# A power of 64 columns on GpSimd in place of thirteen vector steps, and finer steps around it

## The chip, the cores and the metric

The kernel runs on one core of a Trainium2 chip. TensorE multiplies (PE in the views; PEld is its loading of weights), the vector engine is DVE, the scalar engine ACT, GpSimd POOL; SP starts the transfers. The metric is the device time of one execution in microseconds, as the median of several runs.

## The reference, cut to what matters

A decoder layer (L0) runs over 16 sequences of 64 tokens of 256 features, and its result goes through an RWKV block (L1). Everything is fp32.

```
# L0: 16 heads of 16
x = h + attention(layernorm(h))             # own keys, a mask
x = x + attention(layernorm(x), encoder)    # keys and values of the encoder
x = x + gelu(layernorm(x) @ w1 + b1) @ w2 + b2          # 256 -> 1024 -> 256
# L1: 32 heads of 8
xa = _ln(x); sx = previous token of xa - xa
xm = xa + sx * (maa_stack + low-rank mixes)             # five inputs: k, w, v, r, g
w = exp(-exp(time_decay + tanh(xw @ td_w1) @ td_w2));  r, k, v, g = products of xm
s = k_t v_t^T + w_t * s;   out_t = r_t . (u * k_t v_t^T + s)     # over the tokens
og = out by heads;  m = og.mean;  va = ((og - m) ** 2).mean
og = (og - m) / sqrt(va + 1e-5) * gn_w + gn_b           # the group norm
x1 = x + og * g @ Wo.T
xc = _ln(x1); sx2 = previous token of xc - xc
kk = square(relu((xc + sx2 * ffn_maa_k) @ Wfk.T));  rr = sigmoid((xc + sx2 * ffn_maa_r) @ Wfr.T)
return x1 + rr * (kk @ Wfv.T)
```

## The kernel before, in words

The 1024 tokens are cut into four groups (n = 0 to 3) of four sequences, 256 tokens, as two tiles of 128 tokens or two halves of 128 features. A step has a name, an index i and a group n: `mlp_up.2.3` is the third quarter of the MLP's first product of the last group. The table ORDER (line 75) lists for each engine which steps it issues, one after the other; for TensorE it also says which of the eight PSUM banks a step writes. An engine issues its steps in that order whatever is ready, and waits on semaphores: a step that waits holds all that stand behind it on its engine. Steps of neighbouring groups are woven into each other; at the end only the last group is left.

The steps that matter here, as they are before:

- Group norm. TensorE sums the scan's products (`wkv_sum`, `wkv_bonus`), ACT copies them (`heads_out`), TensorE turns them to tokens and takes the mean away (`heads_turn`, written as y_norm in the views since the tiles share memory), ACT squares (`square`, writes xr). The vector engine sums by head (`head_sums`, line 1146: 64 columns, 32 heads of two token tiles), and finds the reciprocal root by thirteen instructions on 128x64 (`newton`, lines 1154 to 1168): one for the variance, three for a first guess from the number's bits, three rounds of three. Each waits for the one before. `head_norm` (line 1176) multiplies, TensorE turns back (`y_turn`), ACT scales (`y_out`), the vector engine gates (`gated`), TensorE multiplies by Wo (`wkv_out`), and `wkv_residual` gives x1.
- Layer norms: `norm_stats` is statistics (line 979), their gathering (982) and the variance (987 or 991) in one step, with `link` between them: the vector engine waits until its own last instruction has finished. GpSimd raises the variance to the power -1/2 (`rsqrt`, lines 1237 and 1242, 2 columns), `norm` (1006) applies it. Linked in the same way are `shifting` (row maximum, line 1024, and subtraction, 1025), `attended_norm` (reciprocals, 1035, and products, 1038, writing o_tok) and `shift` (the difference of neighbours, 1067, and the interpolations, 1057).
- The MLP: `mlp_up` in four quarters, `gelu` for each, and `mlp_down` as one step of 16 products that waits for all four.
- The FFN: `shift.1` ends with four interpolations, two for the key's input xk and two for the gate's input xr; both products (`ffn_key`, `ffn_gate`) wait for all four. ACT then applies ReLU and squares, `ffn_value` multiplies, `finish` stores.

`link`, and what a linked step looks like:

```
def link(ins):
    chain[0] += 1
    ins.then_inc(s_chain_v, 1)
    dve.wait_ge(s_chain_v, chain[0])
```

Of the kernel before, what the change touches and what calls it, by code (L numbers as in the profile page):

```python
# [19 lines left out]
T = GB * SEQ  # L20
# [8 lines left out]
NEWTON = 13  # L29
# [27 lines left out]
for _name, _n in VECTORS:  # L57
# [28 lines left out]
    query.0.2:3 attention_out.1.1:4 lora_in.0.0:2 key.0.2:4 mix.0.0:2056 norm_turn.2.1:1 decay_in.0.0:0 kvr.0.0:5 kvr.1.0:6
    decay_out.0.0:0 spread.0.0:65 spread.1.0:32 kvr.2.0:6 spread.2.0:45 value.0.2:6 mlp_up.0.1:2 spread.3.0:41 bonus.0.0:3
    wkv_sum.0.0:0 mlp_up.1.1:2 wkv_sum.1.0 mlp_up.2.1:2 mlp_up.3.1:1 mix.4.0:6 wkv_sum.2.0 wkv_sum.3.0 wkv_bonus.0.0
    heads_turn.0.0:6 scores.0.2:2034 scores_rest.0.2 gate_in.0.0:5 key.1.2:1 y_turn.0.0:7 mlp_down.0.1:6 wkv_out.0.0:4
    probs_turn.0.2:3 probs_turn.1.2:7 probs_turn.2.2:5 probs_turn.3.2:4 weigh.0.2:31 weigh.1.2 weigh.2.2 weigh.3.2  # L90
    norm_turn.4.0:4 value.1.2:6 attended_turn.0.2:1 norm_turn.3.1:3 attention_out.0.2:4 norm_turn.0.3:3 ffn_key.0.0:6
    ffn_gate.0.0:4 lora_in.0.1:6 norm_turn.1.2:4 mix.0.1:1570 query.1.2:6 ffn_value.0.0:1 scores.1.2:6754 scores_rest.1.2
    kvr.0.1:1 kvr.1.1:7 decay_in.0.1:4 decay_out.0.1:5 spread.0.1:41 mix.4.1:5 spread.1.1:70 probs_turn.4.2:6
    probs_turn.5.2:4 probs_turn.6.2:3 kvr.2.1:2 spread.2.1:61 probs_turn.7.2:0 weigh.4.2:36 weigh.5.2 weigh.6.2 weigh.7.2
    spread.3.1:04 attended_turn.1.2:3 bonus.0.1:6 attention_out.1.2:1 key.0.3:3 query.0.3:1 value.0.3:5 wkv_sum.0.1:0
    wkv_sum.1.1 norm_turn.2.2:7 wkv_sum.2.1 mlp_up.0.2:2 gate_in.0.1:6 wkv_sum.3.1 wkv_bonus.0.1 mlp_up.1.2:1
    heads_turn.0.1:0 mlp_up.2.2:2 scores.0.3:1354 scores_rest.0.3 mlp_up.3.2:2 y_turn.0.1:7 mlp_down.0.2:2 wkv_out.0.1:4
    probs_turn.0.3:6 probs_turn.1.3:5 key.1.3:7 probs_turn.2.3:5 weigh.0.3:46 probs_turn.3.3:2 norm_turn.4.1:5 weigh.1.3
    value.1.3:2 weigh.2.3 weigh.3.3 ffn_key.0.1:5 attended_turn.0.3:6 norm_turn.3.2:4 ffn_gate.0.1:3 attention_out.0.3:4
    lora_in.0.2:7 ffn_value.0.1:4 mix.0.2:7561 norm_turn.1.3:0 query.1.3:7 scores.1.3:1605 scores_rest.1.3 decay_in.0.2:7  # L100
    kvr.0.2:1 kvr.1.2:5 decay_out.0.2:2 spread.0.2:57 probs_turn.4.3:1 probs_turn.5.3:0 kvr.2.2:6 spread.1.2:25 weigh.4.3:71
    probs_turn.6.3:3 weigh.5.3 probs_turn.7.3:3 weigh.6.3 weigh.7.3 spread.2.2:35 bonus.0.2:2 mix.4.2:1 attended_turn.1.3:7
    wkv_sum.0.2:0 attention_out.1.3:6 spread.3.2:17 gate_in.0.2:6 wkv_sum.1.2 norm_turn.2.3:1 mlp_up.0.3:5 mlp_up.1.3:1
    mlp_up.2.3:7 wkv_sum.2.2 wkv_sum.3.2 wkv_bonus.0.2 mlp_up.3.3:4 heads_turn.0.2:0 mlp_down.0.3:2 y_turn.0.2:0
    wkv_out.0.2:0 norm_turn.4.2:2 norm_turn.3.3:2 ffn_key.0.2:0 lora_in.0.3:2 mix.0.3:6471 ffn_gate.0.2:0 decay_in.0.3:4
    kvr.0.3:7 kvr.1.3:1 decay_out.0.3:4 spread.0.3:10 spread.1.3:76 spread.2.3:25 mix.4.3:0 kvr.2.3:7 bonus.0.3:6
    spread.3.3:27 wkv_sum.0.3:5 ffn_value.0.2:2 wkv_sum.1.3 wkv_sum.2.3 wkv_sum.3.3 wkv_bonus.0.3 heads_turn.0.3:2
    gate_in.0.3:0 y_turn.0.3:5 wkv_out.0.3:5 norm_turn.4.3:5 ffn_key.0.3:5 ffn_gate.0.3:0 ffn_value.0.3:5""",
    "act": """
    normed.0.0 key_out.0.0 query_out.0.0 normed.0.1 probs_exp.0.0 value_out.0.0 probs_out.0.0 state_in.0.0 probs_exp.1.0  # L110
    key_out.0.1 probs_exp.2.0 probs_out.1.0 probs_exp.3.0 value_out.1.0 probs_out.2.0 probs_out.3.0 query_out.0.1
    attended.0.0 key_out.1.0 probs_exp.0.1 normed.1.0 probs_exp.1.1 probs_out.0.1 query_out.1.0 probs_exp.2.1 probs_out.1.1
    value_out.0.1 probs_out.2.1 probs_exp.3.1 probs_exp.4.0 probs_out.3.1 probs_exp.5.0 probs_out.4.0 probs_exp.6.0
    probs_out.5.0 probs_out.6.0 attended.0.1 probs_exp.7.0 state_in.1.0 probs_out.7.0 key_out.1.1 attended.1.0 normed.1.1
    query_out.1.1 normed.2.0 value_out.1.1 probs_exp.4.1 gelu.0.0 gelu.1.0 gelu.2.0 probs_out.4.1 gelu.3.0 state_in.2.0
    probs_exp.5.1 probs_exp.6.1 probs_exp.7.1 probs_out.5.1 probs_out.6.1 probs_out.7.1 normed.0.2 normed.3.0 attended.1.1
    lora_out.0.0 kvr_out.0.0 decay_tanh.0.0 kvr_out.1.0 query_out.0.2 decay_exp.0.0 state_in.3.0 key_out.0.2 kvr_out.2.0
    normed.2.1 gelu.0.1 state_in.0.1 value_out.0.2 gelu.1.1 heads_out.0.0 gelu.2.1 square.0.0 gelu.3.1 gate_tanh.0.0
    key_out.1.2 y_out.0.0 probs_exp.0.2 probs_exp.1.2 probs_exp.2.2 probs_exp.3.2 probs_out.0.2 probs_out.1.2 state_in.1.1
    probs_out.2.2 probs_out.3.2 normed.4.0 attended.0.2 normed.3.1 value_out.1.2 ffn_square.0.0 ffn_tanh.0.0 state_in.2.1  # L120
    lora_out.0.1 normed.1.2 query_out.1.2 kvr_out.0.1 decay_tanh.0.1 probs_exp.4.2 kvr_out.1.1 decay_exp.0.1 probs_exp.5.2
    state_in.3.1 normed.0.3 probs_exp.6.2 probs_out.4.2 kvr_out.2.1 probs_out.5.2 probs_exp.7.2 probs_out.6.2 probs_out.7.2
# [84 lines left out]
def build(nc, x, ctxT, s0, state01, self_mask, cross_mask, weights, vectors, rows, consts, out):  # L207
    with ExitStack() as ctx:
# [541 lines left out]
        def _(act):  # L750
# [11 lines left out]
            def normed(i, n):  # L762
# [15 lines left out]
                else:  # L778
# [4 lines left out]
                    if i == 4 and n:  # L783
                        act.wait_ge(s_shift2, n)
# [577 lines left out]
```

## Time and profile before

| | us |
|---|---|
| runs | 386.55, 390.06, 390.23 (median 390.06) |
| profiled execution, its own time | 386.82 |
| its span, first to last instruction | 384.8 |
| TensorE busy | 319.1 (83%) |
| vector engine busy | 265.1 (69%) |
| ACT, GpSimd busy | 156.3 (41%), 110.9 (29%) |
| mean granted TensorE clock | 0.950 |

One execution was recorded; a row of the timeline has its start, its length, its engine and line, and in brackets the idle time before it with what ended it. `x8` on TensorE counts records: an fp32 product is two of them. A clock of 1.00 is the 2.4 GHz level, 0.50 the 1.2 GHz level.

### The profile page before, as it was taken

The numbers are of one execution on the slowest core, as the hardware profiler recorded it, in microseconds if no ns is written. First come the engines' busy times: TensorE is split into PE (matmuls) and PEld (weight loads), VectorE is DVE, ScalarE is ACT, GpSimd is POOL, SyncE is SP. The second block draws the span as 40 slices with busy tenths as digits, with TensorE's granted clock in tenths as the row PEclk, the third lists the DMA queues.
The fourth block names the chain that finished last, engine by engine and source line by source line (L and its number), as shares of the span: only waits on it lengthen the run. The fifth ranks groups of instructions, "written<-read, shape, count | busy, mean of one in ns | idle before, by whom it ended". The sixth has DMA issues, their size and how long they took to land. (4 is left out here: it accounts for less than half of the span.)

```text
span 384.8 us, 6254 instructions
## 1 busy us (share of the span) xinstructions
PE 319.1 (83%) x2376; PEld 232.9 (61%) x2376; DVE 265.1 (69%) x540; ACT 156.3 (41%) x325; POOL 110.9 (29%) x105
## 2 busy tenths in 40 slices
PE   2799697899979989999998999989989468877425
PEld 1677485677755568776675788666557345433314
DVE  4084885456639979959997697569895453597451
ACT  1457466374245255543508443537052122501111
POOL 4073642162171015148230161194200004001000
PEclk9999999899999999999999999999999959969758
DMA  6777010000000000001000000000000000000000
GB/s 203 225 282 268 25 32 0 2 3 0 2 0 1 0 2 3 0 2 57 0 2 0 2 0 3 1 2 2 0 2 28 0 0 2 0 0 27 3 0 27
DMA packets 6221, 11.57 MB, mean 30 GB/s; under 512 B 1840, under 2 KB 5168, under 8 KB 5680
## 3 DMA queue, kind: packets, MB, share of 16 engines
q1 hardware_dynamic: 6192, 11.18, 8.8%
q8 instruction: 19, 0.31, 0.4%
q14 instruction: 10, 0.08, 0.1%
HBM read 10.13 MB, written 1.05 MB: 29 GB/s over the span
## 5 line engine op out<-in xcount | busy, mean ns | idle before, releaser
L493 PE MATMUL bank<-hT,W 128*128 128x256 f32 x224 | 55.1, 395 | 5.4 <-ACT hT L775 4.3
L493 PEld LDWEIGHTS bank<-hT,W 128*128 128x128 f32 x224 | 43.0, 197 | 16.7 <-ACT hT L775 7.1
L1275 POOL TENSOR_TENSOR xm<-xm,xe 128x512 f32<-128x512 f32 x20 | 23.7, 1205 | 59.1 <-DVE xm L1091 59.1
L1125 DVE TENSOR_TENSOR_SCAN wkv<-dec,wkv 128x512 f32<-128x512 f32 x32 | 38.3, 1215 | 0.0
L1261 POOL TENSOR_TENSOR probs<-probs,mask1b 128x512 f32<-128x512 f32 x16 | 22.5, 1431 | 50.0 <-DVE probs L1018 50.0
L493 PE MATMUL bank<-xm,W 128*128 128x256 f32 (+1 forms) x144 | 34.8, 387 | 2.5 <-POOL xm L1275 1.9
L493 PEld LDWEIGHTS bank<-xm,W 128*128 128x128 f32 (+1 forms) x144 | 25.1, 184 | 11.0 <-POOL xm L1275 4.0
L825 ACT ACTIVATE probs<-probs 128x512 f32<-128x512 f32 x32 | 20.0, 629 | 24.8 <-DVE probs L1025 24.7
L1025 DVE TENSOR_TENSOR probs<-probs,row_max 128x512 f32<-128x512 f32 x32 | 29.2, 914 | 1.1
L1018 DVE TENSOR_TENSOR probs<-bank,mask 128x512 f32<-128x512 f32 x32 | 20.5, 683 | 13.1 <-PE bank L493 10.2
L1115 DVE TENSOR_TENSOR wkv<-bank,kT 128x504 f32<-128x504 f32 x32 | 20.7, 669 | 12.7 <-PE bank L493 6.5
L500 PE MATMUL bank<-C,xn 128*128 128x128 f32 x80 | 14.6, 314 | 17.8 <-DVE xn L1006 17.6
L493 PE MATMUL bank<-W,hidden 128*128 128x256 f32 x128 | 28.5, 381 | 0.1
L1024 DVE TENSOR_REDUCE row_max<-probs 128x8 f32<-128x512 f32 x32 | 21.7, 677 | 7.7 <-POOL probs L1261 7.7
L1261 POOL TENSOR_TENSOR probs<-probs,mask2b 128x512 f32<-128x512 f32 x16 | 21.8, 1381 | 16.5 <-DVE probs L1018 16.4
L493 PEld LDWEIGHTS bank<-W,hidden 128*128 128x128 f32 x128 | 24.0, 190 | 3.5 <-ACT hidden L846 0.4
L1091 DVE SCALAR_TENSOR_TENSOR xm<-bank,V,sx 128x256 f32<-128x256 f32 x40 | 16.4, 475 | 11.5 <-PE bank L493 11.5
L500 PEld LDWEIGHTS bank<-C,xn 128*128 128x128 f32 x80 | 9.9, 156 | 23.6 <-DVE xn L1006 15.1
L1237 POOL TENSOR_TENSOR rstd<-var_eps,minus_half 128x2 f32<-128x2 f32 x8 | 5.6, 696 | 59.7 <-DVE var_eps L987 59.7
L775 ACT ACTIVATE hT<-bank,V 128x256 f32<-128x256 f32 x24 | 12.2, 561 | 23.9 <-PE bank L500 23.8
L1242 POOL TENSOR_TENSOR rstd<-var_eps,minus_half 128x2 f32<-128x2 f32 x12 | 9.3, 777 | 42.7 <-DVE var_eps L991 42.4
L830 ACT ACTIVATE probs<-bank 128x512 f32<-128x512 f32 x32 | 18.5, 596 | 6.6 <-PE bank L580 6.4
(120 smaller groups left out, 607.6 us busy)
## 6 DMA issues: line engine op xcount, KB each, us to landing
W<-weights_dram SPq DMA_DIRECT2D x1, 2048.0 KB, 7.5
W<-weights_dram SPq DMA_DIRECT2D x2, 1024.0 KB, 4.9
W<-weights_dram SPq DMA_DIRECT2D x1, 1280.0 KB, 7.4
x_in<-x_in_dram SPq DMA_DIRECT2D x4, 256.0 KB, 4.0
ctx_in<-ctxT_dram SPq DMA_DIRECT2D x4, 256.0 KB, 4.5
out_dram<-result SPq DMA_DIRECT2D x4, 256.0 KB, 2.2
W<-weights_dram SPq DMA_DIRECT2D x1, 768.0 KB, 6.2
W<-weights_dram SPq DMA_DIRECT2D x1, 480.0 KB, 3.4
```

Of the source, the lines that this page charges most:

```text
L493: return nc.tensor.matmul(o, lhsT, rhs, start=start, stop=stop, **kw)
L500: last = nc.tensor.transpose(ps[:, h, t * P:(t + 1) * P], src[:, t, h * P:(h + 1) * P], ident)
L825: A(probs[:, n % 2, i % RG], probs[:, n % 2, i % RG], ACT.Exp).then_inc(s_exped[n % 2], 1)
L830: A(probs[:, n % 2, i % RG].rearrange("p c k -> p (c k)"), bank(f"probsT{i}", n), ACT.Copy).then_inc(s_pt_ev[n % 2], 1)
L1018: v.tensor_tensor(pr, ps, mask_of(a, n, mask1, mask2), ALU.mult).then_inc(s_masked[n % 2], 1)
L1024: link(v.tensor_reduce(row_max[:, n % 2, r, :], probs[:, n % 2, r], AX_X, ALU.max))
L1025: v.tensor_tensor(probs[:, n % 2, r], probs[:, n % 2, r], row_max[:, n % 2, r, :].unsqueeze(2).broadcast_to([P, 8, SEQ]), ALU.subtract).th ...
L1091: last = v.scalar_tensor_tensor(xm[:, f, h, :], ps[:, h, :], vec("maa_stack", 2 * f + h), sx[:, h, :], ALU.add, ALU.mult)
L1115: v.tensor_tensor(wkv[:, j, :, 1:], vb[:, :, 0:SEQ - 1], tokens(kT[:, :, :])[:, :, 0:SEQ - 1], ALU.mult).then_inc(s_kv, 1)
L1125: v.tensor_tensor_scan(line, dec[:, :, :].rearrange("p c t -> p (c t)"), line, 0.0, ALU.mult, ALU.add).then_inc(s_scanned, 1)
L1261: g.tensor_tensor(pr, pr, mask_of(a, n, mask1b, mask2b), ALU.add).then_inc(s_biased[n % 2], 1)
L1275: g.tensor_tensor(tokens(xm[:, f]), tokens(xm[:, f]), xe[:, 0, :, 1:], ALU.add).then_inc(s_mix_done, 1)
```

## The change

1. The thirteen steps `newton` become `head_var` on the vector engine (one instruction, variance plus epsilon) and `head_rsqrt` on GpSimd (one power of 64 columns). `head_norm` waits for it.
2. `link` is gone. What it joined are steps of their own, which wait on semaphores of their own, so that others can stand between: `norm_stats`, `norm_moments`, `norm_var`; `row_maxima`, `shifting`; `weight_sums`, `attended_norm`; `shift`, `lerp_in`, `lerp_key`, `lerp_gate`.
3. `mlp_down` is four steps, each of which waits for its quarter of `gelu` and adds to the same bank; `gelu` of the next group waits for the quarter that it overwrites.
4. `ffn_key` waits for the key's input alone, `ffn_gate` for the gate's. In the last group the key's product goes to two banks, ReLU is applied to each half on ACT, the square is taken by the vector engine, and `ffn_value` starts with the first half.
5. ORDER is new for every engine.

The diff without ORDER, cut to its core:

```
-            def mlp_down(_, n):
-                until(s_gelu[n % 2], 4 * (n // 2) + 4)
-                tokens_out(claim("mlp_down", n), "w2", hidden, 0, F1 // P).then_inc(s_w2_mm[n % 2], 1)
+            def mlp_down(m, n):
+                until(s_gelu[n % 2], 4 * (n // 2) + m + 1)
+                if m == 0:
+                    claim("mlp_down", n)
+                ps = banks[BANKS["mlp_down", n][0]].rearrange("p (t d) -> p t d", t=TT)
+                for t in range(TT):
+                    for k in range(HALF * m, HALF * (m + 1)):
+                        last = mm(ps[:, t, :], hidden[:, k, t * P:(t + 1) * P], w("w2", k, 0, E), t == k == 0, k == F1 // P - 1,
+                                  skip_group_check=True)
+                last.then_inc(s_w2_mm[n % 2], 1)
...
             def ffn_key(_, n):
-                until(s_shift2, n + 1)
+                until(s_key_in, n + 1)
                 features_out(claim("ffn_key", n), "Wfk", 0, xk).then_inc(s_fk_mm, 1)
 
+            def ffn_key_last(_, n):
+                until(s_key_in, n + 1)
+                for m in range(HALF):
+                    ps = claim("ffn_key_last", n, m)
+                    for k in range(HALF):
+                        last = mm(ps[:, 0:T], w("Wfk", k, m * P, (m + 1) * P), xk[:, k, :], k == 0, k == HALF - 1)
+                    last.then_inc(s_fk_last, 1)
...
                 if n:
-                    act.wait_ge(s_w2_mm[1 - n % 2], (n + 1) // 2)
+                    act.wait_ge(s_w2_mm[1 - n % 2], 4 * ((n + 1) // 2) - 3 + m)
...
+            def ffn_relu(h, n):
+
+                act.wait_ge(s_fk_last, h + 1)
+                act.wait_ge(s_gate_in, n + 1)
+                act.wait_ge(s_fv_mm, n)
+                A(kk[:, h, :], bank("ffn_key_last", n, h)[:, 0:T], ACT.Relu).then_inc(s_relu, 1)
...
-                link(last)
+                last.then_inc(s_stats[which], 1)
+
+            def norm_moments(i, n):
+
+                which = 2 if i >= 3 else n % 2
+                dve.wait_ge(s_stats[which], 2 * n + i - 2 if i >= 3 else 3 * (n // 2) + i + 1)
...
-                link(v.tensor_reduce(row_max[:, n % 2, r, :], probs[:, n % 2, r], AX_X, ALU.max))
+                v.tensor_reduce(row_max[:, n % 2, r, :], probs[:, n % 2, r], AX_X, ALU.max).then_inc(s_maxed[n % 2], 1)
+
+            def shifting(i, n):
+
+                r = i % RG
+                dve.wait_ge(s_maxed[n % 2], 8 * (n // 2) + i + 1)
...
-            def newton(k, n):
...
+            def head_var(_, n):
+
+                dve.wait_ge(s_summed, n + 1)
+                v.tensor_scalar(nw[:, 1, :], nw[:, 2, :], 1.0 / S2, EPS, ALU.mult, ALU.add).then_inc(s_head_var, 1)
 
             def head_norm(_, n):
-                dve.wait_ge(s_newton, NEWTON * n + NEWTON)
+                dve.wait_ge(s_head_rstd, n + 1)
...
+            def ffn_square(h, n):
+
+                dve.wait_ge(s_relu, h + 1)
+                v.tensor_tensor(kk[:, h, :], kk[:, h, :], kk[:, h, :], ALU.mult).then_inc(s_kk_last, 1)
...
+            def head_rsqrt(_, n):
+
+                pool.wait_ge(s_head_var, n + 1)
+                g.tensor_tensor(nw[:, 0, :], nw[:, 1, :], minus_half[:, :], ALU.pow).then_inc(s_head_rstd, 1)
```

What ORDER moves, at the two places that matter most. TensorE in the last group's MLP; the output's bank stands ahead of the arrow. `hT` is the first product's input, `hidden` the second's, `y_norm` with C the heads' transposes, first `heads_turn`, then `y_turn`; `xk` is the input of Wo, xn a norm's result. Before:

```order
L493 MATMUL bank0<-rk,C 128x512
L493 MATMUL bank4<-hT,W 128x256 x4
L493 MATMUL bank0<-C,y_norm 128x128 x4
L493 MATMUL bank2<-W,hidden 128x256 x16
L500 MATMUL bank0<-C,y_norm 128x128 x4
L493 MATMUL bank0<-W,xk 128x256 x4
L500 MATMUL bank2<-C,xn 128x128 x8
```

and now:

```order
L512 MATMUL bank4<-C,y_norm 128x128 x4
L512 MATMUL bank6<-W,hidden 128x256 x4
L512 MATMUL bank7<-hT,W 128x256 x4
L519 MATMUL bank4<-C,y_norm 128x128 x4
L512 MATMUL bank6<-W,hidden 128x256 x4
L512 MATMUL bank4<-W,xk 128x256 x4
L512 MATMUL bank6<-W,hidden 128x256 x4
L519 MATMUL bank6<-C,xn 128x128 x8
```

The second product stood in one piece between the heads' transposes and y's; now its quarters stand between the transposes, the product with Wo and the norms, and its first quarter ahead of them all.

The vector engine in the first group's group norm, now (`nw` is the variance; before, the thirteen steps stood between the sums and y_norm with nothing among them):

```order
L1225 TENSOR_REDUCE nw<-xr 128x64
L1231 TENSOR_SCALAR nw<-nw 128x64
L1080 TENSOR_TENSOR probs<-bank,mask 128x512
L1176 SCALAR_TENSOR_TENSOR gate<-gate,bank 128x512
L1085 TENSOR_REDUCE row_max<-probs 128x8
L1238 TENSOR_TENSOR y_norm<-bank,nw 128x512
```

Three steps of other work have moved into the gap between the variance and y_norm. GpSimd in the same place, now:

```order
L1334 TENSOR_TENSOR probs<-probs,mask1b 128x512 x2
L1315 TENSOR_TENSOR nw<-nw,minus_half 128x64
L1334 TENSOR_TENSOR probs<-probs,mask1b 128x512
```

The power stands among the additions of the mask bias for group 2.

## Rows read from the trace of the kernel before

**Rows 1.** The page, part 1: busy us (share) and instructions by engine.

```profile
PE 319.1 (83%) x2376; PEld 232.9 (61%) x2376; DVE 265.1 (69%) x540; ACT 156.3 (41%) x325; POOL 110.9 (29%) x105
```

**Rows 2.** Windows: length, then busy us of PE, PEld, DVE, ACT, POOL; PEclk, DMA.

```profile
40.00:300.00 260.00, 239.28 (x1887) 177.77 (x1888) 200.49 (x405) 120.91 (x253) 85.36 (x76) 0.99 0.02 5
300.00:320.00 20.00, 11.01 (x37) 7.15 (x35) 9.54 (x25) 3.35 (x7) 1.38 (x2) 0.74 0.00 0
...
351.00:385.00 34.00, 16.28 (x58) 11.63 (x56) 13.34 (x35) 5.66 (x10) 2.02 (x3) 0.73 0.05 16
```

**Rows 3.** TensorE's waits on others: us in total, times, longest.

```profile
PE bank L500 <- DVE xn L1006: 17.6, 8, 7.2
PE bank L500 <- DVE y_norm L1176: 5.2, 3, 3.8
...
PE bank L580 <- ACT probs L825: 2.6, 4, 1.1
PE bank L500 <- DVE o_tok L1038: 1.9, 3, 1.3
```

**Rows 4.** Timeline, last group: start, length, engine, instruction [idle before, releaser].

```profile
353.50 1.99 PE L493 MATMUL bank<-xm,W 128*128 128x256 f32 x8
...
354.21 1.02 DVE L1146 TENSOR_REDUCE nw<-xr 128x64 f32<-128x512 f32 x1 [2.02 <-ACT xr L916]
355.26 0.20 DVE L1154 TENSOR_SCALAR nw<-nw 128x64 f32<-128x64 f32 x1
...
358.52 0.69 DVE L1176 TENSOR_TENSOR y_norm<-bank,nw 128x512 f32<-128x512 f32 x1
...
359.26 0.66 PE L500 MATMUL bank<-C,y_norm 128*128 128x128 f32 x4 [3.77 <-DVE y_norm L1176]
```

**Rows 5.** Single tiles, GpSimd: duration ns min/median/max, forms.

```profile
L1237 POOL TENSOR_TENSOR rstd<-var_eps,minus_half x8: 690/696/702, 93.4 to 367.6; 128x2 f32<-128x2 f32 x8
...
L1275 POOL TENSOR_TENSOR xm<-xm,xe x20: 1167/1181/1624, 106.0 to 352.3; 128x512 f32<-128x512 f32 x20
...
L1270 POOL COPY xe<-edge x8: 197/200/674, 54.3 to 368.3; 128x8 f32<-128x8 f32 x8
```

**Rows 6.** Timeline, last MLP: from the heads of group 2 to its FFN.

```profile
291.85 1.05 PE L493 MATMUL bank<-C,y_norm 128*128 128x128 f32 x8
...
292.94 0.60 ACT L916 ACTIVATE xr<-bank 128x512 f32<-128x512 f32 x1
292.94 7.17 PE L493 MATMUL bank<-W,hidden 128*128 128x256 f32 x32
...
302.39 1.99 PE L493 MATMUL bank<-W,xk 128*128 128x256 f32 x8 [1.84 <-DVE xk L1183]
...
307.99 0.66 PE L500 MATMUL bank<-C,xn 128*128 128x128 f32 x4 [3.60 <-DVE xn L1006]
...
310.67 1.12 PE L500 MATMUL bank<-C,xn 128*128 128x128 f32 x4 [2.03 <-DVE xn L1006]
...
312.98 3.78 PE L493 MATMUL bank<-xk,W 128*128 128x256 f32 x8 [1.19 <-DVE xr L1057]
```

**Rows 7.** Timeline, the last FFN's first products.

```profile
369.15 1.12 PE L500 MATMUL bank<-C,xn 128*128 128x128 f32 x4 [3.61 <-DVE xn L1006]
...
372.88 0.87 DVE L1057 SCALAR_TENSOR_TENSOR xr<-kk,V,xe 128x256 f32<-128x256 f32 x2
...
373.81 3.51 PE L493 MATMUL bank<-xk,W 128*128 128x256 f32 x8 [3.54 <-DVE xr L1057]
```

**Rows 8.** Timeline, vector engine: products without a link, then linked steps.

```profile
129.86 0.67 DVE L1132 TENSOR_TENSOR wkv<-wkv,rT 128x512 f32<-128x512 f32 x1
...
131.58 1.27 DVE L1132 TENSOR_TENSOR wkv<-wkv,rT 128x512 f32<-128x512 f32 x2
...
139.56 0.22 DVE L1164 TENSOR_TENSOR nw<-nw 128x64 f32<-128x64 f32 x1
139.82 0.23 DVE L1166 TENSOR_TENSOR nw<-nw 128x64 f32<-128x64 f32 x1
```

More of the change, by code:

```diff
@@ L86 @@
[L86 to L100, printed above, removed]
@@ new lines @@
+    gelu.1.3 heads_out.0.2 gelu.2.3 square.0.2 y_out.0.2 gelu.3.3 state_in.0.3 normed.4.2 normed.3.3 lora_out.0.3
+    ffn_tanh.0.2 state_in.1.3 ffn_square.0.2 kvr_out.0.3 state_in.2.3 decay_tanh.0.3 state_in.3.3 kvr_out.1.3 decay_exp.0.3
+    kvr_out.2.3 heads_out.0.3 square.0.3 gate_tanh.0.3 y_out.0.3 normed.4.3 ffn_relu.0.3 ffn_relu.1.3 ffn_tanh.0.3""",
+    "dve": """
+    norm_stats.0.0 norm_moments.0.0 norm_var.0.0 norm_stats.0.1 norm_moments.0.1 norm.0.0 norm_var.0.1 norm.0.1
+    init_masks.0.0 init_keys.0.0 masking.0.0 masking.1.0 masking.2.0 row_maxima.0.0 shifting.0.0 masking.3.0 row_maxima.1.0
@@ L726, in ffn_key @@
             def ffn_key(_, n):
-                until(s_shift2, n + 1)
+                until(s_key_in, n + 1)
                 features_out(claim("ffn_key", n), "Wfk", 0, xk).then_inc(s_fk_mm, 1)
+            def ffn_key_last(_, n):
[5 more added lines that the diff above has]
+                    last.then_inc(s_fk_last, 1)
             def ffn_gate(_, n):
-                until(s_shift2, n + 1)
+                until(s_gate_in, n + 1)
                 tokens_out(claim("ffn_gate", n), "Wfr", xr).then_inc(s_fr_mm, 1)
             def ffn_value(_, n):
-                until(s_kk, n + 1)
-                tokens_out(claim("ffn_value", n), "Wfv", kk).then_inc(s_fv_mm, 1)
+                if n == GROUPS - 1:
+                    ps = claim("ffn_value", n).rearrange("p (t d) -> p t d", t=TT)
+                    for k in range(HALF):
+                        until(s_kk_last, k + 1)
+                        for t in range(TT):
+                            last = mm(ps[:, t, :], kk[:, k, t * P:(t + 1) * P], w("Wfv", k, 0, E), t == k == 0, k == HALF - 1,
+                                      skip_group_check=True)
+                    last.then_inc(s_fv_mm, 1)
+                else:
+                    until(s_kk, n + 1)
+                    tokens_out(claim("ffn_value", n), "Wfv", kk).then_inc(s_fv_mm, 1)
             weighed, scored = {}, {}
@@ L953, in _ @@
             v = nc.vector
-            chain = [0]
-            def link(ins):
-                chain[0] += 1
-                ins.then_inc(s_chain_v, 1)
-                dve.wait_ge(s_chain_v, chain[0])
             def bank(use, n, i=0):
@@ L979, in norm_stats, with norm_var @@
                     last = v.bn_stats(stats[:, which, t, :], src[:, t, :])
-                link(last)
+                last.then_inc(s_stats[which], 1)
+            def norm_moments(i, n):
+                which = 2 if i >= 3 else n % 2
+                dve.wait_ge(s_stats[which], 2 * n + i - 2 if i >= 3 else 3 * (n // 2) + i + 1)
+                if i >= 3 and (i == 4 or n):
+                    dve.wait_ge(s_l1_norm, 2 * n + i - 3)
+                elif i < 3 and (i or n > 1):
+                    dve.wait_ge(s_l0_norm[n % 2], 3 * (n // 2) + i)
                 for t in range(TT):
                     last = v.bn_aggr(moments[:, which, t, :], stats[:, which, t, :])
-                link(last)
+                last.then_inc(s_moments[which], 1)
+            def norm_var(i, n):
+                which = 2 if i >= 3 else n % 2
+                dve.wait_ge(s_moments[which], 2 * n + i - 2 if i >= 3 else 3 * (n // 2) + i + 1)
                 if i >= 3:
```

299 lines of the change are left out of this document (163 added, 136 removed).

## The prediction

> **What bounds the kernel now.** I read four views in this order. The page's first part says that TensorE is the busiest engine, 319.1 of 384.8 us, with the vector engine next at 265.1 [rows 1]. A share over the whole span hides where it is short of work, so the second view cuts the span into stages [rows 2]. From 40 to 300 us TensorE is busy 239.28 of 260 us at clock 0.99: there it is the bound, and at most 20.7 us can be won. Behind it the share falls: 11.01 of the 20 us from 300 on and 16.28 of the last 34, at a granted clock of 0.74 and 0.73, a mixture of the 2.4 and the 1.2 GHz level. No further group of tokens is left to fill the gaps; one chain of dependent steps sets the end. The third view says whom TensorE waits for [rows 3]: above all the vector engine's xn (17.6 us) and y_norm (5.2 us, 3.8 of it at once). The fourth is the timeline at the places where those waits lie [rows 4, 6, 7].
>
> **The change, part by part.**
>
> *The reciprocal root of the last group.* Thirteen dependent instructions stand between the sums and y_norm, from 355.26 to 358.52 us: 3.26 us, in which TensorE has nothing left but to wait 3.77 us for y_norm [rows 4]. Now one of the thirteen stays (0.20 us), and GpSimd raises 64 columns to a power. With 0.06 us for the way to GpSimd and as much back (an estimate: y_norm's end at 359.21 to TensorE's start at 359.26, the same rows) that is 0.32 us + c, where c is the price of the power; the saving is 2.94 us − c.
>
> What is c? The trace has the same operation with 2 columns at 0.696 us, an addition of 512 columns on the same engine at 1.17 to 1.18 us, and a copy of 8 columns at 0.20 us [rows 5]. From the copy and the addition a column of an addition costs (1.167 − 0.197)/504 = 1.9 ns. If the 0.50 us that a power costs beyond a small copy is paid once, 62 more columns add 0.12 us and c = 0.82 us. If it is paid by the column, c = 0.20 + 64 x 0.25 = 16.2 us. These are the ends. I take 0.82, since the nearest row is the power itself and an engine that adds a column in 1.9 ns does not idle between columns; but no row has two widths, and this is the weakest number of the sum. The term is −2.1 us. What is late next is not the gate: its product on TensorE ends at 355.49 us, ahead of y's transposes in both orders, and these would now come at about 357.1.
>
> Behind the power the vector engine's next instruction, y_norm, waits in its queue, and all others behind it. In the first three groups the new order puts one to three other steps into that gap; in the first, an addition of 512 columns (1.17 us or more) is queued on GpSimd just ahead of the power. So there 13 x some 0.23 us of vector work disappear, but half of the time may return as waiting.
>
> *The MLP's second product in quarters.* In the last MLP, between the heads' transposes (291.85 us) and the FFN's first product (312.98), TensorE runs all 7.17 us of this product at once, then waits 1.84, 3.60, 2.03 and 1.19 us, 8.66 us in all, for steps of the vector engine that follow each other [rows 6]. In the new order a quarter (7.17/4 = 1.79 us) and the last quarter of the first product stand ahead of y's transposes; the chain there (square 0.60, sums 1.02, root 0.32 + 0.82, y_norm 0.69, hops) is some 3.6 us, and 3.58 us of product cover it. The next quarter covers the wait of 1.84, the last one 1.79 of the wait of 3.60; that wait grows by 0.5 us, since the second norm's sums now stand ahead of the first norm's result (they used to run behind it). The wait of 2.03 becomes about 1.3, that of 1.19 about 0.8, because the key's product needs one interpolation instead of two. Sum of waits 0.1 + 0.1 + 2.3 + 1.3 + 0.8 = 4.6 us against 8.66: −4.0 us. Ends: −2 (the second norm comes later because its input is now finished later), −6 (all covered, and the clock stays at its upper level).
>
> *The key's product waits for its own input.* At the end TensorE waits 3.54 us, the last 0.80 of them for the two instructions that make the gate's input, 372.88 to 373.75 us, which the key's product doesn't read [rows 7]. Now it starts after its own: −0.8 us. Squaring in halves is hidden behind the gate's product and I cost it at nothing; if that cover were gone it would cost at most one activation, 0.6 us.
>
> *Linked steps.* 88 times the vector engine waited for its own last instruction before it read the next. Two products without such a wait take 1.27 us for 2 x 0.67, so they overlap by 0.07; two linked ones start 0.26 apart at 0.22 each, a gap of 0.04 [rows 8]. A link thus costs 0.1 us, 88 of them 9 us of vector time. The Trainium skill (VectorE: DVE Perf Modes, section "The DRAIN you can't avoid") says the opposite, that a semaphore after each operation costs nothing extra; by that rule this edit would be worth 0. The trace disagrees by the 0.1 us of rows 8. But the wait only goes where another instruction stands between; in the last chain stats, moments and variance still follow each other, and there I count 0.
>
> *The middle.* From 10 to 300 us TensorE's waits on what these edits shorten are: o_tok 1.9, probs (exponentials fed by the vector engine) 2.6, y_norm 5.2 − 3.8 = 1.4, and xn 17.6 − 7.2 (before the first transposes) − 3.60 − 2.03 − 3.61 (in rows 6 and 7) = 1.2; 7.1 us [rows 3]. With the new order I take half of it, −3.5. The order itself is new on every engine, which no row prices: ends −7.1 and +3.
>
> *Sum.* −2.1 − 4.0 − 0.8 − 3.5 = −10.4 us against the profiled execution's 386.8 us: 376.4. That execution lies with the lowest of the three runs (386.55); the other two, and so the median, lie 3.2 us higher (390.06), and nothing in a row says why. The changed kernel's median can fall on either level, 376.4 or 379.6; I give **377 us**.
>
> **The rivals.**
>
> *The power is paid by the column.* Then c = 16.2 us and GpSimd, not the vector engine, sets the pace at four places. For it: what a power needs beyond a copy, 0.50 us, is far more than the 1.9 ns of a column of an addition, so much arithmetic is done somewhere [rows 5]. Against it: a row of 2 columns can't say where. The last group would lose 13.3 instead of winning 2.1; in each of the three others the vector engine stands in its queue for 13 us more, and as TensorE's own slack is small (20.7 in 260 us) while the vector engine could make up about a quarter (busy 200.49 of 260 us), I let half through, 3 x 6.6 = 20. With −8.3 from the rest that is +25: **412 us**. It decides from about 0.1 us a column (c = 6.3 us), where the losses eat the rest. The Trainium skill (GPSIMD Engine Reference, section 7, "Performance pitfalls for Q7 kernels") says that a chain of dependent fp32 operations costs 4 cycles per element on the chain; by that rule the power is paid by the column. No run here shows it yet. Chance 0.16.
>
> *A middling price*, 40 ns a column: c = 3.2 us, about what thirteen instructions took. The first term is 0 and the second about −2.5: **380 us**. Chance 0.12.
>
> *The new order gives back what it wins.* The second product now holds one PSUM bank from its first quarter to its last while other steps take turns on seven; and steps that are split still stand one behind the other. Then half of the second term and the two small ones hold, and the middle loses 3: −2.1 − 2 − 0.8 + 3 = −1.9 us, **385 to 388 us**. For it: in the middle TensorE has so little slack that an order can lose more than it can win. Chance 0.14.
>
> **How the numbers follow.** The forecast has 0.58. Within it the time runs from 368 (−7.1 in the middle, −6 and the full terms at the end, and the clock's upper level there) to about 386. The range takes in the middling price, and the third rival up to its upper level: **367 to 390**, which leaves out the price by the column and little else. About 1% is what a measurement of this kernel can tell from no change, 386.2 to 394.0 us around the median. Faster: 0.58 x 0.97 + 0.12 x 0.9 + 0.14 x 0.2 = 0.70; same: 0.13; slower: 0.17.
>
> **What the changed profile would show.** The power of 64 columns as a row of its own on GpSimd: under 1 us (forecast), about 3 us, or above 6 us. y's transposes in the last group some 2 us sooner after the sums. In the last MLP four pieces of the second product with short waits between, 4 to 5 us in place of 8.66. The key's last product starting behind the first two interpolations. TensorE's idle time from 40 to 300 us below 20.7. The prediction is wrong if the power is long, if y_norm's wait at the end isn't shorter, or if the middle stage got longer though the end got shorter.

## The result, and the profile after

The changed kernel takes 407.85 us (median of 405.55 to 409.27) against 388.62 us of the kernel before in the same session: ratio 1.0492, 95% interval 1.0407 to 1.0578. It is slower by 4.9%, where the forecast was 377 us, and the range of 367 to 390 us does not hold it. The profiled execution took 409.27 us.

The page's busy line and its row of granted clocks in 40 slices, to be read against [rows 1]:

```profile
PE 325.0 (80%) x2376; PEld 240.2 (59%) x2376; DVE 255.3 (63%) x494; ACT 160.4 (39%) x329; POOL 150.7 (37%) x109
...
PEclk9999998999999959999999599999996879786558
```

GpSimd is busy 39.8 us longer than before and the vector engine 9.8 us less. There are two dips of the clock to 0.5 in the middle, where before it stayed up. The groups of GpSimd's instructions with the power (line, operation, shapes, count | busy us, mean ns | idle before) name the cause:

```profile
L1310 POOL TENSOR_TENSOR rstd<-var_eps,minus_half 128x2 f32<-128x2 f32 x12 | 9.6, 797 | 28.1 <-DVE var_eps L1053 27.6
L1305 POOL TENSOR_TENSOR rstd<-var_eps,minus_half 128x2 f32<-128x2 f32 x8 | 5.6, 699 | 44.6 <-DVE var_eps L1049 44.6
L1315 POOL TENSOR_TENSOR nw<-nw,minus_half 128x64 f32<-128x64 f32 x4 | 42.2, 10555 | 20.7 <-DVE nw L1231 20.7
```

The power of 64 columns takes 10.56 us, not the 0.82 us of the sum. TensorE's waits, against [rows 3] (xn 17.6, y_norm 5.2):

```profile
PE bank L519 <- DVE y_norm L1238: 36.7, 4, 9.9
PE bank L519 <- DVE xn L1068: 15.4, 7, 6.5
PE bank L512 <- DVE wkv L1211: 6.2, 2, 5.0
PE bank L512 <- DVE xk L1128: 3.2, 2, 2.8
```

The wait for y_norm is paid at all four places, the last one like the others. The timeline at the first place, group 0 (start, length, engine, instruction, idle before and its releaser):

```profile
133.39 1.02 DVE L1225 TENSOR_REDUCE nw<-xr 128x64 f32<-128x512 f32 x1
...
134.44 0.20 DVE L1231 TENSOR_SCALAR nw<-nw 128x64 f32<-128x64 f32 x1
134.55 0.69 DVE L1080 TENSOR_TENSOR probs<-bank,mask 128x512 f32<-128x512 f32 x1
134.72 10.56 POOL L1315 TENSOR_TENSOR nw<-nw,minus_half 128x64 f32<-128x64 f32 x1 [2.68 <-DVE nw L1231]
...
136.42 0.68 DVE L1085 TENSOR_REDUCE row_max<-probs 128x8 f32<-128x512 f32 x1
145.25 1.27 POOL L1334 TENSOR_TENSOR probs<-probs,mask1b 128x512 f32<-128x512 f32 x1
145.31 0.69 DVE L1238 TENSOR_TENSOR y_norm<-bank,nw 128x512 f32<-128x512 f32 x1 [8.21 <-POOL nw L1315]
146.06 1.11 PE L519 MATMUL bank<-C,y_norm 128*128 128x128 f32 x4 [8.16 <-DVE y_norm L1238]
...
147.82 3.34 PE L512 MATMUL bank<-W,hidden 128*128 128x256 f32 x8
```

The three steps that the new order put into the gap end at 137.1 us; then the vector engine stands for 8.21 us at y_norm, with all its later steps behind it. The mask's addition stands behind the power on GpSimd (145.25), and TensorE waits 8.16 us. The turn behind the wait takes 1.11 us, where the row of before has 0.66 [rows 4], and a quarter of the second product 3.34 us, where all four took 7.17 [rows 6].

The end, against [rows 7]: the key's product and the two behind it.

```profile
381.32 1.12 PE L519 MATMUL bank<-C,y_norm 128*128 128x128 f32 x4 [9.32 <-DVE y_norm L1238]
384.28 3.78 PE L512 MATMUL bank<-W,xk 128*128 128x256 f32 x8 [1.84 <-DVE xk L1245]
391.66 1.12 PE L519 MATMUL bank<-C,xn 128*128 128x128 f32 x4 [3.60 <-DVE xn L1068]
395.54 3.78 PE L512 MATMUL bank<-xk,W 128*128 128x256 f32 x8 [2.76 <-DVE xk L1128]
399.11 2.29 PE L512 MATMUL bank<-W,xr 128*128 128x256 f32 x8
401.24 1.89 PE L512 MATMUL bank<-W,kk 128*128 128x256 f32 x8
```

And the windows, against [rows 2]: from 40 to 300 us TensorE is busy 233.04 us at clock 0.95, where it was 239.28 at 0.99.

```profile
40.00:300.00 260.00, 233.04 (x1851) 174.77 (x1852) 187.88 (x357) 124.19 (x253) 103.58 (x76) 0.95 0.02 7
300.00:320.00 20.00, 10.12 (x40) 8.41 (x39) 3.38 (x6) 2.59 (x7) 10.55 (x1) 0.74 0.00 0
```

### The profile page after: what moved, and what is told of

It is laid out like the page before. It is cut to its first block and busy times, and to the rows that moved or that the text cites. A ratio compares the mean times of both kernels' runs of the same rounds, so it can differ in the third digit from the quotient of the medians.

```text
span 407.1 us, 6256 instructions
## 1 busy us (share of the span) xinstructions
PE 325.0 (80%) x2376; PEld 240.2 (59%) x2376; DVE 255.3 (63%) x494; ACT 160.4 (39%) x329; POOL 150.7 (37%) x109
## 5 line engine op out<-in xcount | busy, mean ns | idle before, releaser
L1315 POOL TENSOR_TENSOR nw<-nw,minus_half 128x64 f32<-128x64 f32 x4 | 42.2, 10555 | 20.7 <-DVE nw L1231 20.7
L512 PE MATMUL bank<-xm,W 128*128 128x256 f32 (+1 forms) x144 | 36.8, 402 | 1.9 <-POOL xm L1349 1.1
L512 PE MATMUL bank<-W,hidden 128*128 128x256 f32 x128 | 34.4, 424 | 0.0
L519 PE MATMUL bank<-C,y_norm 128*128 128x128 f32 x16 | 4.5, 434 | 36.7 <-DVE y_norm L1238 36.7
L512 PEld LDWEIGHTS bank<-xm,W 128*128 128x128 f32 (+1 forms) x144 | 26.3, 191 | 11.6 <-issue 4.2
L512 PEld LDWEIGHTS bank<-W,hidden 128*128 128x128 f32 x128 | 27.2, 218 | 5.4 <-DVE rk L1182 0.8
L1238 DVE TENSOR_TENSOR y_norm<-bank,nw 128x512 f32<-128x512 f32 x4 | 2.8, 692 | 40.1 <-POOL nw L1315 40.1
L1091 DVE TENSOR_TENSOR probs<-probs,row_max 128x512 f32<-128x512 f32 x32 | 26.5, 835 | 0.4
L519 PEld LDWEIGHTS bank<-C,y_norm 128*128 128x128 f32 x16 | 2.9, 217 | 38.4 <-DVE y_norm L1238 38.4
L1211 DVE TENSOR_TENSOR wkv<-wkv,rT 128x512 f32<-128x512 f32 x32 | 23.2, 745 | 0.2
```

The costliest lines, as they stand in the source:

```text
L512: return nc.tensor.matmul(o, lhsT, rhs, start=start, stop=stop, **kw)
L519: last = nc.tensor.transpose(ps[:, h, t * P:(t + 1) * P], src[:, t, h * P:(h + 1) * P], ident)
L1091: v.tensor_tensor(probs[:, n % 2, r], probs[:, n % 2, r], row_max[:, n % 2, r, :].unsqueeze(2).broadcast_to([P, 8, SEQ]), ALU.subtract).th ...
L1211: v.tensor_tensor(wkv[:, j, :, :], wkv[:, j, :, :], tokens(rT[:, :, :]), ALU.mult).then_inc(s_prod, 1)
L1315: g.tensor_tensor(nw[:, 0, :], nw[:, 1, :], minus_half[:, :], ALU.pow).then_inc(s_head_rstd, 1)
```

## The experiments

Theory A: the price of the power by the column makes the whole loss, and the rest of the change gains. Theory B: the new order and the finer splits lose or gain nothing, and the power costs less than its length. Each set had its own runs of the kernel before (medians 387.3, 390.1, 390.0 and 387.3 us), so the ratios are what is compared.

**The Newton steps back.** From the changed kernel; the power and its step are gone. The Newton steps follow each other, so the steps that the new order put into the gap stand behind y_norm here.

```
-                dve.wait_ge(s_head_rstd, n + 1)
+                dve.wait_ge(s_newton, NEWTON * n + NEWTON)
ORDER: head_var.0.n newton.1.n ... newton.12.n head_norm.0.n
```

> The changed kernel with the twelve Newton steps back on VectorE between the variance and the normalising product, and no power; all other orders as changed. Theory A (the price of the power's 64 columns makes the loss, the rest of the change gains): each of the four places gets back 0.32 + 10.56 - 3.26 = 7.6 us, so 407.9 - 30.4 = 377.5 us (372 to 381), about 0.97 of before. Theory B (the finer splits and the new order gain nothing or lose, and the power costs only some of its duration because VectorE has masking and gating in the wait): 386 to 392 us. Between 381 and 386 both have a share.

372.5 us, ratio 0.9593 (0.9544 to 0.9642): 4% faster than before, 5 us below theory A's figure and inside its range. B falls. TensorE's waits:

```profile
PE bank L519 <- DVE xn L1068: 15.3, 7, 6.4
PE bank L519 <- DVE y_norm L1256: 6.5, 3, 2.6
...
PE bank L519 <- DVE gate L1176: 1.8, 1, 1.8
```

The wait of 1.8 us for the gate is that of the first turn, so the four turns wait 8.3 us where the power makes them wait 36.7; the other large waits are as in the changed kernel. TensorE's waits fall from 77.7 to 50.1 us (all their rows added up), its busy time from 325.0 to 316.5 us; the span falls by 35.8, from 407.1 to 371.3. In group 0 the way from the start of the sums to y_norm is 4.32 us here and 11.92 with the power: 7.60 apart, which is 0.32 + 10.56 − 3.26 to 0.02. Over the four groups that is 30.4 of the 35.8 us.

**The power over fewer columns.**

```
-                g.tensor_tensor(nw[:, 0, :], nw[:, 1, :], minus_half[:, :], ALU.pow)
+                g.tensor_tensor(nw[:, 0, 0:2], nw[:, 1, 0:2], minus_half[:, 0:2], ALU.pow)     # and 0:16
```

> The changed kernel with the power taken over 2 of its 64 columns; the root of the other 62 columns is left out (they hold 1.0 from the start). Theory A: the instruction takes 0.70 us as the others of 2 columns do, each place gets back 9.86 us, 407.9 - 39.4 = 368.5 us (365 to 375). It is also the state that the forecast assumed (a power of 0.82 us), so the forecast's other terms stand if it is at 377 or below. Theory B (order and splits lose): 380 to 390 us even with the short power.

> The same with 16 of the 64 columns (48 left out). A price by the column, on the line through the rows of 2 and of 64 columns (0.378 + 0.159 per column): the instruction takes 2.92 us, and the time stands 4 x 2.22 = 8.9 us above that of 2 columns, about 377 us. A price with a step (a second routine above some size): the instruction takes either below 1.2 us or above 6 us. If VectorE's own work covers the wait up to some length, the time stands less than 5 us above that of 2 columns though the instruction is as long as said.

Both leave the root of the other columns out and serve for their time alone. Two columns: 362.3 us, 0.9336 (0.9283 to 0.9389). Sixteen: 372.8 us, 0.9588 (0.9526 to 0.9651). The power's row of the first, then of the second:

```profile
L1315 POOL TENSOR_TENSOR nw<-nw,minus_half 128x2 f32<-128x2 f32 x4 | 2.8, 696 | 19.8 <-DVE nw L1231 19.8
```

```profile
L1315 POOL TENSOR_TENSOR nw<-nw,minus_half 128x16 f32<-128x16 f32 x4 | 11.6, 2909 | 19.8 <-DVE nw L1231 19.8
```

Three widths lie on one line: 0.696, 2.909 and 10.555 us are 0.378 + 0.159 x columns, the middle one foretold as 2.92. Sixteen columns cost as much as the thirteen steps, in the row (0.32 + 2.91 = 3.23 against 3.26 us) and in the time (0.9588 against 0.9593). From 2 to 16 columns 4 x 2.21 = 8.9 us of instruction become 9.8 us of time (0.0252 of 387.3, within some 3 us). In the traces the way from the sums to y_norm grows by 0.65, 2.20, 2.20 and 2.21 us in the four groups: only in group 0, where three steps stand in the gap, does the vector engine's other work cover a part, 1.6 us.

**The power alone.** The kernel before, with only the power in place of Newton's steps 1 to 12.

```
-    newton.0.0 newton.1.0 ... newton.12.0 head_norm.0.0
+    newton.0.0 head_norm.0.0          # and head_rsqrt.0.n on GpSimd, as in the change
```

> The kernel before with only this edit: steps 1 to 12 of the Newton root give way to the power of 64 columns on GpSimd, placed there ahead of the same neighbours as in the changed kernel; no step is split and the order is otherwise that of before. Theory A: four places lose 7.6 us each, 388.6 + 30.4 = 419 us (412 to 425, more where the masking work behind the power on GpSimd is wanted, since nothing was put into VectorE's wait); the rest of the change is then worth some -11 us. Theory B: 404 to 411 us, the changed kernel's time, and the rest of the change is worth nothing.

425.5 us, 1.0958 (1.0894 to 1.1022), just above the upper end of theory A. The power alone costs 37 us, so the rest of the change gains some 4.7% in its company (1.0492 − 1.0958) and 4.1% without it.

**What the rest gains, piece by piece,** from the kernel with the Newton steps back. First the quarters:

```
-    ... mlp_down.0.n ... mlp_down.1.n ... mlp_down.2.n ... mlp_down.3.n
+    ... mlp_down.0.n mlp_down.1.n mlp_down.2.n mlp_down.3.n      # at the place of the last
```

> From the changed kernel with the Newton steps back (372.5 us, 0.959 of before): the four quarters of each MLP's second product stand together, at the place of the last quarter, so that the product again begins after the fourth gelu. Theory of the forecast's second term: quarters are worth 4 us (2 to 6), so 376.5 us, about 0.970 of before. Rival: the new order has other products to put there and the quarters are worth nothing, 372 to 373.5 us. A third: they are worth far more than the term, in all four MLPs, 379 us or more.

395.5 us, 1.0164 (1.0108 to 1.0220): 22 us more, the third case and far above its bound. Its TensorE in group 0:

```profile
137.94 1.09 PE L519 MATMUL bank<-C,y_norm 128*128 128x128 f32 x4 [5.28 <-DVE gate L1176]
138.82 1.06 PE L599 MATMUL bank<-C,probs 128*128 128x128 f32 x4
139.67 8.67 PE L512 MATMUL bank<-W,hidden 128*128 128x256 f32 x32
```

and in the kernel that keeps the quarters apart:

```profile
132.53 3.62 PE L512 MATMUL bank<-W,hidden 128*128 128x256 f32 x16
137.98 0.63 PE L519 MATMUL bank<-C,y_norm 128*128 128x128 f32 x4 [1.83 <-DVE gate L1176]
138.44 0.60 PE L599 MATMUL bank<-C,probs 128*128 128x128 f32 x4
138.88 1.89 PE L512 MATMUL bank<-W,hidden 128*128 128x256 f32 x8
```

The turn starts at the same time in both. Where two quarters stand ahead of it they are done in the time of the root; behind it they come on top, and the products after a wait of 5.28 us are slower (the turn 1.09 us for 0.63, the whole product 8.67 for the 7.17 of [rows 6]). But this edit moved work as well as joining it. So the whole product stood ahead of the turn next:

> From the changed kernel with the Newton steps back (0.959 of before): the last three MLPs' second products are whole again, but stand just ahead of the turn of the normalised heads that follows (for the last MLP the fourth gelu moves ahead of the gate's input on ScalarE, which the order needs). At the place of the last quarter, behind that turn, the whole product cost 22 us. If the quarters' worth is that they stand on both sides of the turn's wait and that each begins when its gelu is done: the first part is kept here, only the wait for the gelus returns, 2 to 6 us, so 375 to 379 us (0.965 to 0.976). If splitting as such is worth the 22 us: 390 us or more. If it is worth nothing but the place: 372 to 374 us.

379.8 us, 0.9765 (0.9693 to 0.9837). Most of the 22 us was the place. Splitting a product that is already well placed, with the earlier start of its first quarters, is worth 1.7% of 390.0, 6.7 us, over three MLPs, a little more than its case had foretold; the two intervals leave some 3 to 10 us, and the move of the last MLP's fourth gelu is in it.

```
             def ffn_key(_, n):            # and ffn_key_last
                 until(s_key_in, n + 1)
+                until(s_gate_in, n + 1)
```

> From the same kernel: the key's product in the RWKV feed-forward waits for both interpolations again (its own and the gate's), in every group. Third term: 0.8 us for the last group, 373.3 us or 0.961 to 0.963 of before, hardly apart from 0.959. Rival: the wait is paid in all four groups at about 0.9 us, 376 us or 0.969.

374.5 us, 0.9628 (0.9579 to 0.9676). Against 0.9593 the difference of 1.4 us lies within the two intervals, so time does not settle it; the trace shows the wait come back for both inputs:

```profile
PE bank L512 <- DVE xr L1130: 3.8, 2, 3.6
```

At the end the key's product starts 4.70 us behind the turn of xn (355.30 to 360.00), where it is 3.87 us without this edit: 0.8 us, as the term said.

```
-    ... norm_stats.i.n ... norm_moments.i.n ... norm_var.i.n ...
+    ... norm_stats.i.n norm_moments.i.n norm_var.i.n ...          # likewise the other split steps
```

> From the same kernel: the split vector steps stand side by side again, each earlier piece moved down to its last one (statistics, moments and variance; row maxima and shift; reciprocal and product), with nothing put between them. Fourth term of the forecast: a split is worth nothing at the end, 372 to 374 us (0.959 to 0.964). Rival: most of the 14.8 us that the kernel without the power gains is the links of the middle, hidden between other steps: 378 us or more (0.975), with the DVE idle between pieces of one step and the product of the scores waiting for it.

378.4 us, 0.9730 (0.9674 to 0.9786): 1.4%, 5.3 us (some 2 to 8 by the intervals). The rival's bound is reached in time (378 us), not quite in the ratio (0.975); the fourth term was not nothing. The page's busy line has 274.0 us of the vector engine here, against 266.7 with the same 542 instructions woven:

```profile
PE 319.5 (84%) x2376; PEld 236.0 (62%) x2376; DVE 274.0 (72%) x542; ACT 160.2 (42%) x329; POOL 106.7 (28%) x105
```

But 4.7 of those 7.3 us belong to one operation, the subtraction of the row maximum, at 960 ns a piece against 821, and its length goes with what GpSimd does beside it, not with a wait. In the kernel before, which has `link`, it takes 0.69 us where GpSimd adds nothing at the time (12 of 32) and 0.78 to 1.33 us where GpSimd adds beside it nearly all the time (14 of 32):

```profile
143.34 5.86 POOL L1261 TENSOR_TENSOR probs<-probs,mask1b 128x512 f32<-128x512 f32 x4 [7.75 <-DVE probs L1018]
147.02 1.04 DVE L1025 TENSOR_TENSOR probs<-probs,row_max 128x512 f32<-128x512 f32 x1
150.38 0.69 DVE L1025 TENSOR_TENSOR probs<-probs,row_max 128x512 f32<-128x512 f32 x1
```

The edit also moved the earlier pieces to a later place. How much of the 5.3 us is the waiting, the place or this neighbour stays open.

**Shorter roots.** Eight Newton steps for twelve, and one instruction on ScalarE:

```
-    h = -0.5 q;  three rounds of  t = y*y;  t = t*h;  y = (t + 1.5) * y
+    two rounds of  t = (y * -0.5) * y;  t = t*q;  y = (t + 1.5) * y
```

> From the same kernel: the root in 8 Newton steps where there were 12 (two rounds where there were three, and the factor of -0.5 taken into the round's first step). Theory A: VectorE's dependent steps stand on the path at each of the four places, 0.25 us each, so 4 x 4 x 0.25 = 4 us less, 368.5 us (367 to 370), 0.949 of before. Rival: the wait of TensorE there is ended by something else, and the time stays at 372.5 us.

367.6 us, 0.9459 (0.9404 to 0.9514), 5.2 us less: the way from the sums to y_norm is 1.0 us shorter in each of the four groups, and TensorE's wait for y_norm fell from 6.5 to 3.5 us. Of the versions that compute the whole root this has the lowest median.

```
+                A(nw[:, 0, :], nw[:, 1, :], ACT.Abs_reciprocal_sqrt).then_inc(s_head_rstd, 1)
```

> The changed kernel with the root as one instruction of 64 columns on ScalarE (absolute value's reciprocal root) in place of the power on GpSimd. By the page's rows a ScalarE instruction of this size takes 0.2 to 0.4 us and a table load 1.28 us, one for the root and one back. If only the load for the root lies on the path: 1.28 + 0.3 + 0.32 (the variance) = 1.9 us in place of 3.26, so 4 x 1.4 = 5.4 us less than with the Newton steps, 367 us (0.945). If the load is done in the wait ahead: 362 to 364 us. If the second load delays the affine step behind the turn too: 372 us.

369.8 us, 0.9497 (0.9439 to 0.9554), not apart from the eight steps, and between its first and its third case. From the sums to y_norm it is 4.51, 4.94, 1.77 and 4.70 us in the four groups, with the Newton steps 4.32, 5.29, 4.32 and 4.30: only in group 2 is the way clearly shorter. In group 0 of this kernel the table is loaded in front of the root, behind other work in ScalarE's queue:

```profile
134.55 0.58 ACT L917 ACTIVATE gate<-bank 128x512 f32<-128x512 f32 x1
135.02 0.62 ACT L848 ACTIVATE probs<-probs 128x512 f32<-128x512 f32 x1
...
135.66 1.28 ACT L963 ACT_TABLE_LOAD   x1
136.96 0.26 ACT L963 ACTIVATE nw<-nw 128x64 f32<-128x64 f32 x1
137.24 0.69 DVE L1222 TENSOR_TENSOR y_norm<-bank,nw 128x512 f32<-128x512 f32 x1 [0.80 <-ACT nw L963]
```

**Is the rest of the loss the clock?** Idle products in the changed kernel keep TensorE busy while the power runs:

```
                 ps = claim("yT", n)
+                for _j in range(32):                     # then (16, 0, 0, 18)[n]
+                    mm(ps[:, 0:E], ident, w("w1", 0, 0, E))
                 until(s_normed, n + 1)
```

> The changed kernel, power of 64 columns and all, with 32 idle products of 128x256 (7.5 us at the full clock) ahead of the turn in each group, into the bank that the turn overwrites; they compute nothing that is used. Theory: of the 33.9 us that the power costs, 27.6 are TensorE's waits and 8.5 the products that run at half the clock behind each wait; with TensorE busy the clock stays up and the 8.5 come back, 398 to 401 us (1.025 of before). Rival: the slow products behind the wait are hidden beside other engines, and the time stays at 406 to 409 us, or rises where the idle products run past the wait's end.

439.5 us, 1.1280 (1.1213 to 1.1347): far above both cases, since 32 such products took 13.98 us and in two groups began only behind the wait. (In [rows 6] 7.17 us is the time of 16 products, each with two records.) So once more with products that fit:

> The filled wait again, with idle products that fit: one idle product took 0.437 us in the run above, twice what was assumed, so that 32 of them outlasted the wait by 5.6 us, and in groups 1 and 2 they stood behind the wait because the bank was still held. Now 16 (7.0 us) in group 0, where TensorE waits 8.2 us, 18 (7.9 us) in the last group, where it waits 9.3, none in groups 1 and 2. Theory: the products behind a filled wait run at the full clock; in the run above the turn to the last product's start took 17.1 us in the last group against 19.9 without idle products, and group 0's next three groups of products took 3.1 us against 5.5. So 2.8 + 2.4 = 5.2 us less than the changed kernel: 402 us (400 to 404), about 1.034 to 1.038 of before. Rival: the slow products are hidden beside other engines in group 0, and only the last group's 2.8 us come back, 405 us; or nothing does, 407 to 408 us (1.049).

406.0 us, 1.0475 (1.0427 to 1.0522), not apart from the 1.0492 of the changed kernel; the 5.2 us are not there, but the intervals would hide 2 or 3. In group 0 the trace does as said:

```profile
137.74 7.07 PE L512 MATMUL bank<-W,C 128*128 128x256 f32 x32
146.06 0.66 PE L519 MATMUL bank<-C,y_norm 128*128 128x128 f32 x4 [1.25 <-DVE y_norm L1241]
146.55 0.60 PE L599 MATMUL bank<-C,probs 128*128 128x128 f32 x4
146.99 1.89 PE L512 MATMUL bank<-W,hidden 128*128 128x256 f32 x8
```

The turn starts at 146.06 us in both kernels; the same quarter took 3.34 us without the idle products, and the turn of o_tok behind them starts at 155.75 us instead of 158.04: 2.3 us, and y_norm of group 1 starts as much sooner (228.94 for 231.28). Windows of both kernels, first without and then with the idle products, show the granted clock (the number behind GpSimd's busy time) of the stretch behind the wait at 0.53, almost the 1.2 GHz level, and at 1.00:

```profile
138.00:146.00 8.00, 0.00 (x0) 0.00 (x0) 0.69 (x2) 0.00 (x0) 8.00 (x2) 0.66 0.00 0
146.00:151.00 5.00, 4.94 (x17) 4.27 (x18) 3.03 (x6) 2.03 (x4) 3.27 (x3) 0.53 0.00 0
```

```profile
138.00:146.00 8.00, 6.81 (x32) 5.67 (x30) 0.69 (x2) 0.00 (x0) 8.00 (x2) 1.00 0.00 0
146.00:151.00 5.00, 4.94 (x31) 4.54 (x32) 3.27 (x6) 3.63 (x7) 3.28 (x3) 1.00 0.00 0
```

In the last group nothing is won: from the turn to the start of the last product it is 20.0 us, against 19.9: the products that follow the waits there are slow again.

## Why the prediction was wrong, point by point

**The step that failed** is the price c in "The reciprocal root of the last group": "I take 0.82, since the nearest row is the power itself and an engine that adds a column in 1.9 ns does not idle between columns". Measured, c is 10.56 us. The 0.50 us that a power of 2 columns costs beyond a copy was taken as paid once; by the line through the three widths 0.32 us of the 0.70 is the price of the two columns. The speed of an addition said nothing about an operation that needs some eighty times as long per column (159 against 1.9 ns). The term is +7.6 us instead of −2.1. The Trainium skill (GPSIMD Engine Reference, section 7) has a chain of dependent fp32 operations paid per element; the three widths agree that the power is paid so, but no run shows that it is such a chain.

**The rival that came true, and its sum.** It gave 412 us, near the 407.85, but by luck: its errors cancel. Its c was 16.2 us, since it took a fixed part of 0.20 where the line has 0.378. It let half of the wait through in the first three groups, since the vector engine "could make up about a quarter". It made up nothing: y_norm starts 9.4, 18.1, 27.5 and 36.7 us later than with the Newton steps in groups 0 to 3; without the 1.8 us that lie ahead of the first sums that is 8.7 us a group, more than the 7.6 of the root. With c = 10.56 and half let through the rival would have said 386.8 + 7.6 + 3 x 3.8 − 8.3 = 397.5. Why all of it came through is in the rows of group 0: an engine with a quarter of its time free can't use it while it stands in its queue, and TensorE, which has no such reserve, waits as long. Its turning point, 0.1 us a column (c = 6.3), holds: between 16 and 64 columns the ratio rises by 0.0904 over 7.65 us of c, and reaches 1 at c = 2.91 + 7.65 x 0.0412/0.0904 = 6.4 us. That too is luck: it set 8.3 us of gain against two and a half places (the last in full, three by half), where the runs have 14.8 us against four.

**The sum with the c that it assumed** can be read from the power of two columns: 362.3 us, 25.0 below before, where the terms gave 10.4. So had c been what the forecast took, the time would still have missed the range, below it (367). Two things were too small. The root was counted at its price in the last group alone, and elsewhere only within the waits of the middle; from the Newton steps to two columns it is 10.2 us, 2.5 a group, so the other three are some 7.7. And the rest gained 14.8 us (372.5 against 387.3), not 8.3.

**The second product in quarters** (−4.0, in the last MLP): right, in the state that it assumed. With a power as short as its c, that of two columns, the last MLP's waits are these, 4.3 us where [rows 6] have 8.66 and the forecast 4.6:

```profile
288.86 0.66 PE L519 MATMUL bank<-C,xn 128*128 128x128 f32 x4 [2.39 <-DVE xn L1068]
290.96 1.02 PE L519 MATMUL bank<-C,xn 128*128 128x128 f32 x4 [1.44 <-DVE xn L1068]
292.48 2.98 PE L512 MATMUL bank<-xk,W 128*128 128x256 f32 x8 [0.50 <-DVE xk L1128]
```

The turn of y_norm no longer waits there, and the product with Wo starts 0.1 us behind the quarter ahead of it. With the Newton steps back the turn waits 2.27 us, and the waits are 6.5 us in all; with the power of 64 columns it waits 9.88.

**The key's own input** (−0.8): the start came as said. From the turn of xn to the key's product it is 3.88 us in the changed kernel (391.66 to 395.54) and 4.66 in [rows 7]. The time is given back behind it: with the Newton steps back the key's input is turned at 355.00 us and the span ends at 371.3, 16.3 us, against 15.65 before (369.15 to 384.8) and 16.8 where the key waits for both inputs again. The gate's product takes 3.11 us there, before 1.89, at a granted clock of 0.58 (362.4 to 365.4 us) against 1.00 (377.2 to 379.0 us).

**Linked steps** (0) and **the middle** (−3.5): together too small. Splitting, with its order, is worth 5.3 us by the kernel with its steps side by side, all of it ahead of the last chain: y_norm of group 3 starts at 351.62 us there, with the pieces woven at 343.91, and the stretch behind it is 26.9 us against 27.4. In the kernel before it starts at 358.52, so 14.6 us were won by then, and the last stretch grew by 1.1 us (27.4 against 26.3). The forecast had looked for 4.8 us behind y_norm of group 2, in the terms of the quarters and the key. With the Newton steps 1.5 us less up to y_norm of group 3 (58.66 against 60.17 us) and 1.1 us more behind it came out. With two columns it is 6.0 us less (54.19 us), of which the shorter root of group 3 is 2.2, and nothing behind it (26.3 us both).

**What stays open.** Of the 35.8 us of span that the power costs, 30.4 are its length less that of the steps. Of the 5.4 left, 1.8 lie ahead of the first sums (133.39 against 131.63 us), where the two kernels do the same, and are no price of the power: with 16 columns and with eight Newton steps, alike up to there too, these sums start at 133.53 and 133.26 us. That leaves 3.6. Behind group 0's wait 2.3 us come back when TensorE is kept busy, in the trace. In group 1 the next two quarters take 5.18 us behind the power's wait and 3.62 with the Newton steps; in group 2 the next quarter is slow in both (3.62 and 3.50 us). Whether that costs time wasn't tried. The times show none of it: 2.3 us are 0.6%, less than they can tell.

## What to carry to other kernels

An instruction that is in the trace at one width has no price at another: a fixed part and a part per column can't be told apart by one row, and a much cheaper operation on the same engine was no bound. Ask what the engine that waits holds up: here a step that stalled in the middle of an ordered queue let all of its time through, though its engine was free for a quarter of the time. And when a change bundles a loss with gains, take the one piece out before giving up the rest: here the change without its power is 4% faster than before, and with a shorter root 5%.

## What the runs showed of the hardware

GpSimd's power on 128 partitions took 0.378 us + 0.159 us per fp32 column (2, 16 and 64 columns). On ScalarE the reciprocal root of the same 128x64 took 0.26 us, behind a table load of 1.28 us. In group 0, behind a wait of 8.16 us, TensorE's products ran at a granted clock of 0.53 (a quarter of the second product took 3.34 us); with idle products in the wait it was 1.00, and the same quarter took 1.89 us. In the kernel before, a subtraction of 512 columns on the vector engine took 0.69 us where GpSimd added nothing and 0.78 to 1.33 us beside one of GpSimd's additions.
